# Top-k graph layer: in the first block VectorE squares tiles 11 and 13 as well, the hidden rows are finished in pairs, tile 0 goes by half chunks and tile 5 by chunks

**Profile.** One profiled execution on the slowest core, in us unless ns is written; L12 is line 12 of the kernel. 1 busy time (PEld: TensorE's weight loads), 2 busy tenths in 40 slices (PEclk: granted clock), 3 DMA queues, 4 the chain that ended last, 5 costly groups with the idle time before them and its releaser, 6 DMA issues.

```text
span 926.2 us, 6375 instructions
## 1 busy us (share of the span) xinstructions
PE 915.6 (99%) x2474; PEld 434.0 (47%) x2474; DVE 845.0 (91%) x453; ACT 817.0 (88%) x335; POOL 186.9 (20%) x84
## 2 busy tenths in 40 slices
PE   8999999999999999999999999999999999999997
PEld 4554344444444444444444444444444444456545
DVE  6889899999999999999999899979999899997973
ACT  6889989989898999979899798996989889996981
POOL 0000000073001900046000650007300091001901
PEclk9999999999999999999999999999999999999999
DMA  9999968889887898878988789887988879887500
GB/s 350 415 424 426 411 255 343 312 294 340 323 304 287 311 330 323 299 283 318 350 288 314 282 321 328 319 291 279 336 327 303 321 279 331 319 307 272 204 23 25
DMA packets 40033, 281.73 MB, mean 304 GB/s; under 512 B 2880, under 2 KB 19520, under 8 KB 24256
## 3 DMA queue, kind: packets, MB, share of 16 engines
q1 hardware_dynamic: 31504, 276.77, 79.6%
q10 hardware_dynamic: 8496, 4.52, 1.6%
HBM read 277.09 MB, written 4.19 MB: 304 GB/s over the span
## 4 chain that ended last, share of the span: by engine, by line
PE 88%; SPq 3%; DVE 3%; DMA 2%; ACT 2%; issue 1%; POOL 0%; POOLq 0%; DVEq 0%
PE accT L793 75%; PE accT L802 10%; DMA ring<-adj_tiles 2%; SPq L277 2%; PE turned L836 1%; SPq L274 1%; PE last_acc L802 1%; DVE pair_mark L546 1%; ACT ring L406 1%; ACT ring L402 1%; DVE marks L553 0%; DVE ring L527 0%; DVE hid L496 0%; DVE ring L502 0%; SPq L286 0%
## 5 line engine op out<-in xcount | busy, mean ns | idle before, releaser
L793 PE MATMUL accT<-ring,hid 128*128 128x512 f32 x1792 | 773.9, 593 | 3.5 <-ACT ring L406 1.6
L793 PEld LDWEIGHTS accT<-ring,hid 128*128 128x128 f32 x1792 | 338.5, 190 | 425.6 <-issue 422.4
L406 ACT ACTIVATE ring<-ring 128x4096 f32<-128x4096 f32 x123 | 441.3, 3615 | 7.5 <-DVE ring L502 4.8
L402 ACT ACTIVATE ring<-ring 128x4096 f32<-128x4096 f32 x86 | 310.5, 3610 | 67.6 <-DVE ring L527 64.8
L546 DVE SCALAR_TENSOR_TENSOR pair_mark<-ring 128x4096 bf16<-128x4096 f32 x60 | 265.2, 4420 | 31.2 <-issue 24.8
L527 DVE TENSOR_SCALAR ring<-ring 128x4096 f32<-128x4096 f32 x86 | 194.0, 2285 | 2.5 <-DMA ring<-adj_tiles 2.5
L502 DVE SCALAR_TENSOR_TENSOR ring<-ring 128x4096 f32<-128x4096 f32 (+2 forms) x50 | 177.8, 3567 | 7.8 <-DMA ring<-adj_tiles 7.2
L264 POOL TENSOR_TENSOR neg_mean<-moments,pool_const 128x8 f32<-128x8 f32 x7 | 15.1, 2156 | 693.7 <-DVE moments L587 693.7
L553 DVE TENSOR_TENSOR marks<-marks,pair_mark 128x4096 bf16<-128x4096 bf16 x60 | 137.5, 2292 | 2.0
L802 PE MATMUL accT<-ring,hid 128*128 128x512 f32 (+1 forms) x256 | 104.2, 540 | 0.0
L802 PEld LDWEIGHTS accT<-ring,hid 128*128 128x128 f32 x256 | 45.0, 191 | 35.5 <-issue 31.3
(11 more groups left out here) (65 smaller groups left out, 199.7 us busy)
## 6 DMA issues: line engine op xcount, KB each, us to landing
ring<-adj_tiles SPq DMA_DIRECT2D x123, 2048.0 KB, 7.9
ring<-adj_tiles SPq DMA_DIRECT2D x19, 512.0 KB, 13.0
x_sb<-x SPq DMA_DIRECT2D x8, 512.0 KB, 9.0
hid<-xT_tiles SPq DMA_DIRECT2D x15, 256.0 KB, 14.8
out<-norm_sb ACTq DMA_DIRECT2D x7, 512.0 KB, 8.8
ring<-adj_tiles SPq DMA_DIRECT2D x2, 256.0 KB, 3.7
hid<-xT_tiles ACTq DMA_DIRECT2D x1, 256.0 KB, 3.3
out<-norm_sb ACTq DMA_DIRECT2D x1, 256.0 KB, 2.3
```

The source lines that it names most:

```text
L402: nc.scalar.activation(ring[:, t % R, :, :], ring[:, t % R, :, :], ACT.Square).then_inc(act_squared, 1)
L406: nc.scalar.activation(ring[:, t % R, :, :], ring[:, t % R, :, :], ACT.Tanh).then_inc(filtered, 1)
L793: last = nc.tensor.matmul(accT[:, parity, a, :], hid[:, t, c * D:(c + 1) * D], ring[:, t % R, c, a * BANK:(a + 1) * BANK], start=(t == 0 a ...
```

**Timings so far.**

| what | before |
|---|---|
| median of the runs | 928.53 us |
| the profiled execution's own time, and its span | 928.03 us, 926.2 us |
| TensorE busy (PE) | 915.6 us, 99% |
| VectorE busy (DVE) | 845.0 us, 91% |
| ScalarE busy (ACT) | 817.0 us, 88% |
| ScalarE tanh of a whole tile (line 406), mean | 3615 ns |
| ScalarE square of a whole tile (line 402), mean | 3610 ns |
| VectorE relu of a whole tile (line 527), mean | 2285 ns |
| VectorE count of a pair (line 546), mean | 4420 ns |
| PE idle before line 793, ended by ScalarE's line 406 | 1.6 us in two waits |
| PE idle before line 793, ended by ScalarE's line 390 | 1.6 us in one wait |
| granted TensorE clock over the span | 0.998 |

**Task.**

```python
# x: 8192 x 128, adj: 8192 x 8192, mostly zero, all float32
sim = tanh(adj * adj)                       # simlar is adj
filt = sim * (adj > 0)
new_adj = the TOPK = 350 largest of each row of filt, the others set to 0
h2 = tanh(x @ W_proj + b_proj)
feat = relu(new_adj @ (h2 @ W_gcn) + b_gcn)
out = layernorm(x + feat)                   # over the last axis
```

**Modification.** The tuple of tiles that VectorE squares in block 0 gets 11 and 13. Tile 5 joins the tiles that go by chunks. All four chunks of tile 0 are squared, passed through tanh and waited for by halves of 512 columns. Hidden groups 6 to 15 get their bias and their tanh two at a time, in one instruction of each engine, of 1024 columns. The two groups of such a pair become ready together.

```diff
--- before.py
+++ after.py
@@ -16,10 +16,10 @@
 FOLD_LAG = 2
 
 
-FIRST_DVE_SQUARES = (0, 1, 2, 5, 8)
+FIRST_DVE_SQUARES = (0, 1, 2, 5, 8, 11, 13)
 DVE_SQUARES = (0, 1, 4, 8, 12)
 
-CHUNKED = (0, 1, 2, 3, 4)
+CHUNKED = (0, 1, 2, 3, 4, 5)
 
 PIECES = ((0, 4), (4, 3), (7, 1))
 
@@ -207,9 +207,10 @@
         HIDDEN_FIRST = (0, 1)
         HIDDEN_AFTER = {0: (2,), 1: (3,), 2: (4, 5), 3: (6, 7), 4: (8, 9), 5: (10, 11), 6: (12, 13), 7: (14, 15)}
 
-        FINISHED_BEHIND = {1: (2,), 4: (5,), 6: (6, 7), 7: (8, 9), 8: (10, 11), 9: (12, 13), 10: (14, 15)}
-
-        AMID = {0: {2: 1}, 3: {1: 3}, 4: {1: 4}}
+        FINISHED_BEHIND = {1: (2, 1), 4: (5, 1), 6: (6, 2), 7: (8, 2), 8: (10, 2), 9: (12, 2), 10: (14, 2)}
+
+        AMID = {3: {1: 3}, 4: {1: 4}}
+        AMID_HALVES = {(0, 0): 0, (2, 1): 1}
 
         XT_AHEAD = {1: (2,), 2: (3,), 3: (4, 5), 4: (6, 7), 5: (8, 9), 6: (10, 11), 7: (12, 13), 8: (14, 15)}
 
@@ -227,9 +228,9 @@
 
             return turned[:, q % 4, :] if q % 4 < 2 else accT[:, 1, q % 4 - 2, :]
 
-        def half_chunk(a):
-
-            return ring[:, 0, 0, a * BANK:(a + 1) * BANK]
+        def half_chunk(c, a):
+
+            return ring[:, 0, c, a * BANK:(a + 1) * BANK]
 
         LAST = len(PIECES) - 1
         NPIECES = len(PIECES)
@@ -290,7 +291,7 @@
 
             sp.dma_start(proj_sb[:, :], proj_consts).then_inc(proj_loaded, 16)
             for a in range(BANKS):
-                sp.dma_start(half_chunk(a), adj_tiles[0, 0, :, 0, a * BANK:(a + 1) * BANK]).then_inc(halves_loaded[a], 16)
+                sp.dma_start(half_chunk(0, a), adj_tiles[0, 0, :, 0, a * BANK:(a + 1) * BANK]).then_inc(halves_loaded[a], 16)
             load_xT(1)
             for c in range(1, TC):
                 load_chunk(0, c)
@@ -367,21 +368,28 @@
 
         @block.scalar
         def _(act):
-            def hidden(q):
-                act.wait_ge(hidden_biased, q + 1)
-                nc.scalar.activation(hid[:, q, :], hid[:, q, :], ACT.Tanh).then_inc(hidden_ready, 1)
+            def hidden(q, groups=1):
+                act.wait_ge(hidden_biased, q + groups)
+                nc.scalar.activation(hid[:, q:q + groups, :], hid[:, q:q + groups, :],
+                                     ACT.Tanh).then_inc(hidden_ready, groups)
+
+            def tanh_halves():
+                for c in range(TC):
+                    for a in range(BANKS):
+                        last = c == TC - 1 and a == BANKS - 1
+                        if last:
+                            act.wait_ge(squared, 1)
+                        else:
+                            act.wait_ge(half_squared, BANKS * c + a + 1)
+                        nc.scalar.activation(half_chunk(c, a), half_chunk(c, a), ACT.Tanh).then_inc(
+                            filtered if last else half_filtered, 1)
+                        if (c, a) in AMID_HALVES:
+                            hidden(AMID_HALVES[c, a])
 
             def tanh_chunks(t, between):
                 for c in range(TC):
-                    if t == 0 and c == 0:
-                        act.wait_ge(half_squared, 1)
-                        nc.scalar.activation(half_chunk(0), half_chunk(0), ACT.Tanh).then_inc(half_filtered, 1)
-                        hidden(0)
-                        act.wait_ge(half_squared, 2)
-                        nc.scalar.activation(half_chunk(1), half_chunk(1), ACT.Tanh).then_inc(half_filtered, 1)
-                        continue
                     if c < TC - 1:
-                        act.wait_ge(chunk_squared, t * (TC - 1) + c)
+                        act.wait_ge(chunk_squared, (t - 1) * (TC - 1) + c + 1)
                     else:
                         act.wait_ge(squared, t + 1)
                     if t in CHUNK_SQUARES:
@@ -428,14 +436,17 @@
                 first = b == 0
                 for t in range(NT):
                     if first and t in CHUNKED:
-                        tanh_chunks(t, AMID.get(t, {}))
+                        if t == 0:
+                            tanh_halves()
+                        else:
+                            tanh_chunks(t, AMID.get(t, {}))
                         if t == 1:
                             act.dma_start(gcn_sb[:, :], gcn_consts).then_inc(gcn_loaded, 16)
                     else:
                         tanh_tile(b, t)
                     if first:
-                        for q in FINISHED_BEHIND.get(t, ()):
-                            hidden(q)
+                        if t in FINISHED_BEHIND:
+                            hidden(*FINISHED_BEHIND[t])
                     if not first and t == AT_EVACUATE:
                         evacuate(b - 1, 1 - parity)
                     if not first and t == (AT_NORM if b < NIB - 1 else NT - 1):
@@ -491,26 +502,35 @@
 
         @block.vector
         def _(dve):
-            def add_hidden_bias(q):
-                dve.wait_ge(hidden_product, q + 1)
+            def add_hidden_bias(q, groups=1):
+                dve.wait_ge(hidden_product, q + groups)
+                if groups == 2:
+                    products = turned[:, :, :] if q % 4 == 0 else accT[:, 1, :, :]
+                    products = products.rearrange("p g (c d) -> p (g c) d", c=TC)
+                else:
+                    products = hidden_psum(q).rearrange("p (c d) -> p c d", c=TC)
                 nc.vector.tensor_tensor(
-                    hid[:, q, :].rearrange("p (c d) -> p c d", c=TC),
-                    hidden_psum(q).rearrange("p (c d) -> p c d", c=TC),
-                    bias_p.unsqueeze(1).broadcast_to([P, TC, D]), ALU.add).then_inc(hidden_biased, 1)
+                    hid[:, q:q + groups, :].rearrange("p g (c d) -> p (g c) d", c=TC), products,
+                    bias_p.unsqueeze(1).broadcast_to([P, groups * TC, D]), ALU.add).then_inc(hidden_biased, groups)
 
             def square(part, done):
                 nc.vector.scalar_tensor_tensor(out=part, in0=part, scalar=0.0, in1=part, op0=ALU.max,
                                                op1=ALU.mult).then_inc(done, 1)
 
+            def square_halves():
+                for c in range(TC):
+                    for a in range(BANKS):
+                        if c == 0:
+                            dve.wait_ge(halves_loaded[a], 16)
+                        elif a == 0:
+                            dve.wait_ge(chunk_loaded[c], 16)
+                        last = c == TC - 1 and a == BANKS - 1
+                        square(half_chunk(c, a), squared if last else half_squared)
+                        if (c, a) in AMID_HALVES:
+                            add_hidden_bias(AMID_HALVES[c, a])
+
             def square_chunks(t, between):
                 for c in range(TC):
-                    if t == 0 and c == 0:
-                        dve.wait_ge(halves_loaded[0], 16)
-                        square(half_chunk(0), half_squared)
-                        add_hidden_bias(0)
-                        dve.wait_ge(halves_loaded[1], 16)
-                        square(half_chunk(1), half_squared)
-                        continue
                     dve.wait_ge(chunk_loaded[t * TC + c], 16)
                     done = chunk_squared if c < TC - 1 else squared
                     if t in CHUNK_SQUARES:
@@ -591,12 +611,15 @@
                 first = b == 0
                 for t in range(NT):
                     if first and t in CHUNKED:
-                        square_chunks(t, AMID.get(t, {}))
+                        if t == 0:
+                            square_halves()
+                        else:
+                            square_chunks(t, AMID.get(t, {}))
                     else:
                         square_tile(b, t)
                     if first:
-                        for q in FINISHED_BEHIND.get(t, ()):
-                            add_hidden_bias(q)
+                        if t in FINISHED_BEHIND:
+                            add_hidden_bias(*FINISHED_BEHIND[t])
                         if t in FIRST_MARK:
                             mark_pair(b, FIRST_MARK[t])
                         if t in FIRST_ADD:
@@ -783,11 +806,14 @@
                 by_bank = [(a, c) for a in range(BANKS) for c in range(TC)]
                 by_chunk = [(a, c) for c in range(TC) for a in range(BANKS)]
                 for a, c in by_bank if t in (0, NT - 1) and not chunks else by_chunk:
-                    if t == 0 and c == 0 and chunks:
-                        pe.wait_ge(half_filtered, a + 1)
+                    if t == 0 and chunks:
+                        if c == TC - 1 and a == BANKS - 1:
+                            pe.wait_ge(filtered, 1)
+                        else:
+                            pe.wait_ge(half_filtered, BANKS * c + a + 1)
                     elif chunks and a == 0:
                         if c < TC - 1:
-                            pe.wait_ge(chunk_filtered, t * (TC - 1) + c)
+                            pe.wait_ge(chunk_filtered, (t - 1) * (TC - 1) + c + 1)
                         else:
```

**Estimate beforehand.** The prediction took TensorE, 99% busy, as the bound, with waits only in block 0. A gain of 2.2 us at tiles 11 to 15 less 0.25 at tile 6 made about 2.0 us: 926.5 us, range 925.6 to 928.2.

**After the run.** Run time stayed within half a per cent, down by 0.18%.

| | before | after |
|---|---|---|
| median of 22 runs each | 928.75 us | 927.32 us |
| lowest and highest | 927.76, 930.57 us | 926.16, 928.82 us |
| the profiled execution's own time, and its span | 928.03 us, 926.2 us | 926.89 us, 925.1 us |
| VectorE busy | 845.0 us | 849.0 us |
| ScalarE busy | 817.0 us | 810.2 us |

The ratio is 0.9982, with a 95% interval of 0.9977 to 0.9988: faster by about 1.7 us (1.1 to 2.1 us, the ratio times 928.75). That is 0.18%, just under the 0.2% at which the prediction set its bound for "faster".

The account below looks back on a forecast made before the run.

Parts of the forecast that it names:

- its bound for "faster": Whole kernel: faster by over 0.2% had chance 0.55, within 0.2% 0.41, slower by over 0.2% 0.04.
- The main cause: Block 0, tiles 11 to 15: ScalarE's square and tanh pace TensorE; 1.06 us wait plus 4 x 0.28, 2.2 us to gain.
- Early waits: Block 0: halves let tile 0 go on about 1.0 us sooner, chunks remove tile 5's 0.58 us wait; both lost at tile 6.
- The loss at tile 6: Block 0: tile 6 waits for a pair of hidden groups, starting at about 60.35 instead of 60.12; 0.25 us lost.
- VectorE's relu of tile 6: Block 0: it comes no earlier, so ScalarE still finishes tile 6's tanh at 59.2.
- Tile 12: Block 0: its relu ends at 97.7 and its tanh at 105.0, just when TensorE wants it, so no wait.
- the larger chance, 0.55: Whole kernel: the chance given to faster by over 0.2%.
- VectorE entered block 1: End of block 0: VectorE enters block 1 when it did before, as it spent idle time on the squares.
- The way to slower: Block 0: tile 5's chunks land late, pushing VectorE's chain by 5 us; tile 15 starts 2.6 us later, 931.1 us.

**Why the prediction was right, and where it was short.**

**The main cause.** In the kernel before, TensorE ran tiles 11 to 15 of the first block at ScalarE's pace. ScalarE squared and took tanh of each, 3.60 + 3.62 us, and TensorE's tiles started 7.16 us apart, where TensorE alone needs 6.87. The chain of waits of the kernel before shows the five starts:

```profile
99.25 7.11 PE accT L793 x16
106.41 7.11 PE accT L793 x16
113.57 7.11 PE accT L793 x16
120.72 7.11 PE accT L793 x16
127.88 48.30 PE accT L793 x112
```

With tiles 11 and 13 squared on VectorE the way from tile 8's start to tile 15's fell from 50.45 us (127.88 - 77.43) to 48.39 us (126.43 - 78.04): 2.06 us. The prediction named this cause. The proof has two sides: with these two squares alone on the kernel before, the time was 926.6 us against 928.6 us, ratio 0.9978 (0.9969 to 0.9987); with everything but the squares it was 928.41 us, ratio 0.9998 (0.9989 to 1.0006). So the halves, the chunks of tile 5 and the pairs gained nothing that the runs can tell.

The prediction gave the cause 2.2 us, a wait of 1.06 us and four times 0.28. It wrote 36.16 us for five tiles, 7.15 each, but a fifth of 36.16 is 7.23; that row holds 81 records, one more than five tiles have, and the starts above give 7.16. Nor is 1.06 the whole wait: from tile 8 to tile 11 it was 21.82 us where three tiles need 20.61, so 1.21 us were lost, as the modelled ends of the matmuls hide a part. Seven tiles at 6.87 us are 48.09, so 2.36 us could be gained.

**Early waits.** It was predicted that halves would let tile 0 go on about 1.0 us sooner, that chunks would remove the wait of tile 5, and that both would be lost at tile 6. That came out. From VectorE's start on chunk 1 to TensorE's, it was 2.36 us before (10.78 - 8.42) and 1.41 us after (10.67 - 9.26), 0.95 less. The wait of 0.58 us at tile 5 was gone, and one of 1.28 us stood at tile 6. Tile 6's relu sits in VectorE's row of work, and no halves or chunks brought it forward.

**Tile 6.** The loss at tile 6 was predicted as 0.25 us and was 0.51 us (60.63 instead of 60.12). VectorE's relu of tile 6 was to come when it did before, and came 0.32 us later (50.04 instead of 49.72). Some 0.2 us of this are the change's own: squaring tile 5 by four chunks held VectorE for 4.54 us (47.82 - 43.28), where one instruction held it for 4.35 (47.52 - 43.17). The other 0.11 us is that VectorE began on tile 5 later.

The other part is the pair of hidden groups. One instruction for two groups took ScalarE 1.04 us where two took 1.13 us, but tile 6 had to wait for both; with the groups one by one again it started 0.57 us after its tanh instead of 0.99. The Trainium skill, "VectorE: DVE Perf Modes", section "The TRN2 errata — SBUF-src ops pay a fixed extra latency per instruction", says that VectorE's and ScalarE's instructions on SBUF data pay a fixed extra cost each. The trace agrees with a cost per instruction: joining two saved 0.09 us on ScalarE. On VectorE, whose additions read PSUM, the four pairs between tile 7 and tile 12 saved 0.26 us together (39.79 us from the one relu to the other, 40.05 with the groups one by one). So the pairs lose 0.42 us at tile 6 and give some of it back at tile 12.

**Tile 12.** It was predicted that tile 12's tanh would end at 105.0 us, "just when TensorE wants it". This step failed, by a small amount. TensorE could have taken tile 12 at 105.52 us (78.04 + 4 x 6.87) and got it at 105.82: 0.30 us lost. The prediction put tile 12's relu at a fixed moment. In truth VectorE worked without a gap from the arrival of tile 7's load to that relu, 39.79 us of work (96.08 - 56.29), and the load came 0.63 us later in this execution than in the one before (56.29 instead of 55.66). The square of tile 11 had put 2.13 us more into that row, and used up the margin. With the count of tiles 8 and 9 moved behind tile 12's relu, ScalarE's wait of 2.59 us for this relu was gone, and TensorE ran from tile 8 on without a wait.

**The sum.** Of the 2.36 us that could be gained from tile 8 to tile 15, 0.30 stayed at tile 12, and 0.61 us were lost until tile 8 (78.04 instead of 77.43; 0.51 of them at tile 6). That leaves 1.45 us in the two profiles, against 1.43 us between the medians (927.32 and 928.75 us) and 1.7 us by the ratio of the runs. Predicted were 2.0 us and 926.5 us; the measured time lies in the predicted range of 925.6 to 928.2, but the larger chance, 0.55, had gone to more than 0.2%, and it was 0.18%.

That the forecast came this near is in part luck, as two sizes were off in opposite ways: the gain that could be had was put 0.16 us too small, and the loss at tile 6 0.26 us too small. Tile 12's wait was put at nothing. Had tile 7's load come when it did in the execution before, tile 12 would have been ready for TensorE, and the gain would have been near 1.75 us (an estimate: 1.45 + 0.30). How often the loads come late in one kernel and in the other can't be said from one profile each, so what exactly separates 2.0 from 1.7 us stays open; the interval of 1.1 to 2.1 us holds both.

**The other steps.** VectorE entered block 1 at 120.35 us, 120.18 before, as predicted: the two squares, about 4.27 us more of work, went into 1.13 and 3.15 us of idle time that it had before its counts of tiles 10 to 13. The way to slower, tile 5's chunks late by 5 us, did not come: the relu that follows them was 0.32 us late. Halves and chunks were not run without each other, nor the squares of tile 11 and of tile 13, so the share of each is not shown.

**What to carry to other kernels.**

When one engine is the bound, look for stretches where another engine's two instructions per tile just exceed its own time: 7.16 against 6.87 us showed no wait in the table of idle time, only in the starts of the tiles. Removing an early wait gained nothing here while a later one hung on a row of work that the change did not shorten; follow that row back to the load where it begins, for its moment moves from one execution to the next. When work is moved to an engine, order it so that what the bound engine needs next comes first and the bookkeeping after it; here that removed the last wait, of 0.3 us, which was too small to be told in the time.

**What the runs showed of the hardware.**

The moment at which the first loads are there is not the same in every execution. The loads up to the second chunk of the first tile had the same order and size in all six profiled kernels, and VectorE began on that chunk between 8.42 and 10.09 us. The relu of tile 7 followed between 55.61 and 58.54 us; both of these are from kernels whose loads are the same up to there. The execution with the latest ones took 930.57 us, where the same kernel's median was 928.41 us.

TensorE's granted clock fell from 1.00 to 0.50 (1.2 GHz) in one execution, after a wait of 2.06 us for chunk 1 of tile 0, and six matmuls took 7.11 us instead of 5.42. In the other five profiles, with waits of 0.32 to 1.64 us there, it stayed at 1.00. The Trainium skill, "TensorE: Matmul & The Clock Gate", section "What's actually happening", calls 1.2 GHz the default state which activity releases. The trace agrees as far as it goes, with 0.50 after the wait and 1.00 again from 16 us on, under matmuls; its start does not show the default state, as the clock was 1.00 from the span's first 2 us on. Halves of chunk 1 shorten just this wait, by 0.95 us, so they may guard late executions against it; no comparison here shows that in the time.
